# Attention's second pass behind the expert tiles, contexts in halves, first rows loaded earlier

## The diff under test

In layer 0 a pair's second pass stands behind all of its tiles, also in pairs 1 and 2 (and the first pass of pairs 0 to 2 is spread over 34 half steps instead of 22). The eight units of a sequence run in the order 0, 2, 4, 6, 1, 3, 5, 7, and the context is made in two calls of 64 matmuls, the first (CA) behind the sixth unit's scores. In pair 0 the rows of pair 1's first tiles are loaded ahead of the second sequence's stacks. Layer 1 keeps its order.

```diff
@@ -41,6 +41,7 @@
 NSLOT, YSLOT = 8, 4
 
 MADE = (2, 3)
+UNITS = ((0, 2, 4, 6, 1, 3, 5, 7), (0, 1, 2, 3))
 
 EXPERT_STEPS = ({2 + 3 * i: e for i, e in enumerate(range(4, E))}, {1 + 2 * i: e for i, e in enumerate(range(2, E))})
 EARLY_BY = 4
@@ -161,7 +162,7 @@
 
     nu = (8, 4)[n]
     B, C = (lambda b, u: ("B", (b, u))), (lambda b, c: ("C", (b, c)))
-    MT, OUT = (lambda b: ("MT", b)), (lambda b: ("OUT", b))
+    MT, OUT, CA = (lambda b: ("MT", b)), (lambda b: ("OUT", b)), (lambda b: ("CA", b))
     scored = [("A", (b, u)) for b in range(2) for u in range(nu)]
     scored.insert(scored.index(("A", (1, 1))), MT(0))
     made = [("P", k) for k in range(MADE[n])]
@@ -171,8 +172,8 @@
         if it:
             first.remove(("A", (0, 0)))
             head = [("A", (0, 0))]
-        second = [[B(0, 0), B(0, 1)], [B(0, 2), B(0, 3)], [B(0, 4), B(0, 5)], [B(0, 6), B(0, 7)], [C(0, 0)],
-                  [B(1, 0), B(1, 1)], [OUT(0), B(1, 2), B(1, 3)], [B(1, 4), B(1, 5)], [B(1, 6), B(1, 7)], [C(1, 0)]]
+        second = [[B(0, 0), B(0, 1)], [B(0, 2), B(0, 3)], [B(0, 4), B(0, 5), CA(0)], [B(0, 6), B(0, 7)],
+                  [B(1, 0), B(1, 1), C(0, 0)], [B(1, 2), B(1, 3)], [B(1, 4), B(1, 5), OUT(0)], [B(1, 6), B(1, 7), CA(1)], [], [C(1, 0)]]
     else:
         first = [("V", 0)] + scored
         head, first = (made, first) if it == 0 else (first[:3], first[3:])
@@ -181,7 +182,7 @@
     first += [MT(1)] if it == PAIRS - 1 else made[:1] + [MT(1)] + made[1:]
     half_steps = 2 * (tiles + 2)
     tail = TAIL[n]
-    if n == 1 or tiles == STEP_TILES[n]:
+    if n == 1:
         m = half_steps - len(second) - tail
     else:
         m, tail = half_steps, 0
@@ -555,6 +556,11 @@
                             elif kind == "MT":
                                 fill_max(n, it, g)
                             elif kind == "B" and g[1] == NU[n] - 1 and it < PAIRS - 1:
+                                if it == 0 and g[0] == 1:
+                                    all_scattered(sp, n)
+                                    sp.wait_ge(s.zstore, 64)
+                                    for x in plan.pop((0, 0)):
+                                        load_rows(n, *x)
                                 fill_stacks(n, it + 1, g[0])
                         if it == 0 and i - 1 in EXPERT_STEPS[n] and EXPERT_STEPS[n][i - 1] + 2 < E:
                             e = EXPERT_STEPS[n][i - 1] + 2
@@ -564,9 +570,6 @@
                         if it and i % 2:
                             for x in plan.pop((it, i // 2), []):
                                 load_rows(n, *x)
-                    if it == 0:
-                        all_scattered(sp, n)
-                        sp.wait_ge(s.zstore, 64)
                     for at in sorted(x for x in plan if x[0] == it):
                         for x in plan.pop(at):
                             load_rows(n, *x)
@@ -765,10 +768,10 @@
                         act.wait_ge(l.w2_done, buffer_count(n, it, t))
                         act.activation(ah[:, t % 2, :], AT[:], ACT.Copy).then_inc(l.hi_done, 1)
 
-                    def exponentials(b, u):
-
-                        act.wait_ge(l.b_done, 2 * nu * it + nu * b + u + 1)
-                        b2 = 2 * (u % 2)
+                    def exponentials(b, j):
+
+                        act.wait_ge(l.b_done, 2 * nu * it + nu * b + j + 1)
+                        u, b2 = UNITS[n][j], 2 * (j % 2)
                         if n == 0:
                             if not tiles and b == u == 0:
                                 all_scattered(act, n, 1)
@@ -1011,10 +1014,11 @@
                             x_ = nc.tensor.transpose(o[0:h2, t * P:(t + 1) * P], f32(mm[:, b, t, 0:h2]), ident)
                         x_.then_inc(l.m_full, 1)
 
-                    def scores(b, u):
-
-                        i = b * nu + u
-                        if u == 0:
+                    def scores(b, j):
+
+                        i = b * nu + j
+                        u = UNITS[n][j]
+                        if j == 0:
                             pe.wait_ge(s.max_in[b], MAX_IN[n] + 16 * 2 * (it + 1))
                         if i >= 2:
                             pe.wait_ge(l.exp_done, 2 * nu * it + i - 1)
@@ -1022,7 +1026,7 @@
                             pe.wait_ge(l.max_done, 2 * nu * it + 2 * nu - 1 + i)
                         else:
                             pe.wait_ge(s.made_lo, MADE_BASE[n] + MADE[n] * (it + 1) + 2 + i)
-                        q0, b2 = b * SEQ, 2 * (u % 2)
+                        q0, b2 = b * SEQ, 2 * (j % 2)
                         for t in range(2):
                             o = S[:, b2 + t, :]
                             if n == 0:
@@ -1041,12 +1045,12 @@
                                           qst[0:KROWS + 2, 2 * u:2 * u + 2, q0 + t * P:q0 + SEQ], stop=True)
                         x_.then_inc(l.b_done, 1)
 
-                    def context(b, c):
-
-                        o = use_m(f"C{b}{c}")
-                        pe.wait_ge(l.exp_done, 2 * nu * it + nu * b + nu // NC[n] * (c + 1))
+                    def context(b, c, half=1):
+
+                        o = M[:] if n == 0 and half else use_m(f"C{b}{c}")
+                        pe.wait_ge(l.exp_done, 2 * nu * it + nu * b + (nu // NC[n] * (c + 1) if half else nu // 2))
                         if n == 0:
-                            for i in range(4):
+                            for i in (2 * half, 2 * half + 1):
                                 for kt in range(2):
                                     for lo in (0, SEQ):
                                         for g in range(G0):
@@ -1062,7 +1066,8 @@
                                         at = 2 * SEQ * kt + (i % 2) * (SEQ - kt * P)
                                         x_ = acc_(o[32 * i:32 * i + 32, lo + kt * P:lo + SEQ], w,
                                                   pt1[:, 2 * c + i // 2, at:at + SEQ - kt * P], start=(kt == 0 and lo == 0), stop=(kt == 1))
-                        x_.then_inc(l.m_full, 1)
+                        if half:
+                            x_.then_inc(l.m_full, 1)
 
 
                     def weights_at(t):
@@ -1125,6 +1130,8 @@
                                 turn_max(g)
                             elif kind == "B":
                                 scores(*g)
+                            elif kind == "CA":
+                                context(g, 0, 0)
                             elif kind == "C":
                                 context(*g)
                             else:
```

## The computation

```python
xn = _layernorm(x)
x = x + _L0_attn_ref(xn, ...) + _L0_ffn_ref(xn, ...)   # 16 heads of 8, window of 32 to each side; top 2 of 8 experts, gelu
xn = _layernorm(x)
x = x + _L1_attn_ref(xn, ...) + _L1_ffn_ref(xn, ...)   # 8 heads, causal; top 1 of 8 experts, relu
# layer 0 attention, per head and window of keys:
probs = softmax(where(valid, q @ k.T, -inf)); ctx = probs @ v; out = ctx @ Wo.T + bo
# layer 0 experts:
y = gelu(h @ W1[e] + b1[e]) @ W2[e] + b2[e] + x;  out = sum_e gate[e] * y
```

## Baseline

| | before |
|---|---|
| median of 3 runs | 591.68 us |
| profiled execution, its own time | 592.18 us |
| span of its profile | 590.3 us |
| TensorE (PE) busy | 457.9 us, 78% |
| VectorE (DVE) busy | 368.1 us, 62% |
| ScalarE (ACT) busy | 244.6 us, 41% |
| GpSimd (POOL) busy | 142.8 us, 24% |
| mean granted TensorE clock | 0.898 of full speed |

### Profiler output for the unedited kernel

How to read it: one execution, slowest core, us unless ns; L and a number is a source line. 1 busy time by engine, 2 the same in 40 slices (tenths; PEclk the granted TensorE clock), 3 DMA queues, 4 the chain that set the end, 5 groups by cost and what they waited for, 6 DMA issues and landing times.

```text
span 590.3 us, 11965 instructions
## 1 busy us (share of the span) xinstructions
PE 457.9 (78%) x4093; PEld 359.6 (61%) x4094; DVE 368.1 (62%) x866; ACT 244.6 (41%) x428; POOL 142.8 (24%) x145
## 2 busy tenths in 40 slices
PE   1752587879988879988879986658669988998991
PEld 1541475657857758767758764436348767776771
DVE  7686495137762357752467738868657577767664
ACT  2513112434459724457734435322613532451530
POOL 8035775001121111211101234007200110220110
PEclk9965556989999999999999998865899999999997
DMA  8996759330121220132210061086770460352004
GB/s 241 183 47 189 191 153 106 117 91 10 39 97 55 58 69 16 38 103 60 63 45 20 22 192 36 5 208 200 213 152 8 126 153 15 103 138 51 17 17 147
DMA packets 74299, 55.91 MB, mean 95 GB/s; under 512 B 15085, under 2 KB 65656, under 8 KB 74248
## 3 DMA queue, kind: packets, MB, share of 16 engines
q1 hardware_dynamic: 70728, 47.95, 35.5%
q0 software_dynamic: 3520, 7.27, 4.2%
HBM read 32.98 MB, written 21.87 MB: 93 GB/s over the span
## 4 chain that ended last, share of the span: by engine, by line
PE 56%; DVE 22%; DMA 7%; SPq 6%; issue 6%; ACT 3%; POOL 1%; ACTq 0%; DVEq 0%; POOLq 0%
PE S L831 18%; PE XY L831 9%; PE M L831 7%; PE AT L1098 4%; DVE vm L1523 3%; PE HB L1086 2%; SPq L508 2%; PE HB L1090 2%; PE HB L1091 2%; PE HB L1087 2%; DMA wt<-ytok 2%; DVE cn L1523 2%; SPq L457 2%; PE XY L1078 1%; DMA qd<-trr 1%
## 5 line engine op out<-in xcount | busy, mean ns | idle before, releaser
L643 POOL DMA_INDIRECT ytok<-tr x62 | 59.2, 956 | 346.4 <-DVE tr L1546 346.4
L831 PE MATMUL S<-cb 128*128 128x320 bf16 (+2 forms) x448 | 111.5, 302 | 32.5 <-DVE mx L1497 7.7
L831 PE MATMUL S<-kst,qst 96*128 96x160 f32 (+2 forms) x384 | 85.3, 342 | 0.0
L831 PEld LDWEIGHTS S<-cb 128*128 128x128 bf16 x448 | 38.4, 105 | 67.6 <-issue 24.5
L831 PE MATMUL XY<-wt,trr 128*128 x496 | 69.3, 282 | 1.1 <-DVE trr L1533 1.0
L831 PEld LDWEIGHTS S<-kst,qst 96*128 96x128 f32 x384 | 66.3, 227 | 3.7
L831 PE MATMUL S<-qst,kst 98*128 98x320 f32 (+1 forms) x192 | 66.5, 434 | 0.0
L831 PEld LDWEIGHTS XY<-wt,trr 128*128 128x128 f32 x496 | 61.5, 190 | 3.2 <-issue 2.9
L831 PE MATMUL M<-pt,vm 128*32 128x160 f32 (+2 forms) x768 | 47.9, 317 | 16.0 <-DVE cn L1525 7.2
L1544 DVE TENSOR_SCALAR tr<-XY,tr 128x128 f32<-128x128 f32 x62 | 21.7, 350 | 61.5 <-PE XY L831 61.1
L1497 DVE TENSOR_REDUCE mx<-S 128x4 f32<-128x640 f32 x64 | 52.4, 820 | 7.2 <-PE S L831 6.9
(11 more groups left out here) (247 smaller groups left out, 849.9 us busy)
## 6 DMA issues: line engine op xcount, KB each, us to landing
qst<-qd SPq DMA_DIRECT2D x24, 256.0 KB
raw<-in_L_ffn_W SPq DMA_DIRECT2D x16, 256.0 KB, 4.9
raw<-in_L_ffn_w SPq DMA_DIRECT2D x16, 256.0 KB, 3.8
tr<-xbuf SPq DMA_DIRECT2D x62, 65.0 KB, 2.1
kst<-kd SPq DMA_DIRECT2D x24, 128.0 KB
qst<-qd SPq DMA_DIRECT2D x96, 32.0 KB
wt<-ytok SPq DMA_DIRECT2D x12, 256.0 KB, 4.6
xbuf<-trr SPq DMA_DIRECT2D x1, 2496.0 KB, 20.4
```

What stands on the lines that cost most here:

```text
L643: pool.indirect_dma_start(ytok[n], bass.IndirectOffsetOnAxis(ap=xrow[:, k, P:P + 1].bitcast(I32), axis=0), ys[:, t % YSLOT, :], None).then ...
L831: return mm_(o, w, x, start=start, stop=stop, skip_group_check=True)
```

## Expected

The prediction took TensorE to set the time in layer 0. Its terms, -6 + 10 + 2 - 4 + 1 = +3 us, less perhaps 3 us at later hand-overs, gave about 592 us; it predicted 591 us, range 581 to 602 us.

## On the chip

Change in run time: -0.63%.

| | before | after |
|---|---|---|
| median, 20 runs each | 592.79 us | 588.90 us |
| range | 586.90 to 596.38 us | 584.74 to 591.19 us |
| ratio of after to before, 95% interval | | 0.9937 (0.9914 to 0.9960) |
| profiled execution, its own time | 592.18 us | 584.95 us |
| span of its profile | 590.3 us | 583.0 us |

A forecast was written before the change was run, and what follows sets the result against it.

The forecast's parts named there:

- Only idle time can move: Layer 0, TensorE: the change removes no arithmetic, so only TensorE's idle time can change.
- The second pass alone leaves 2 us idle where the mixed one left 5.3 us, so the reordering brings 3 us a pair: Looped pairs 1 and 2, second pass behind the tiles: less TensorE idle time, -3 us a pair, -6 us for two.
- Thin tile steps cost 5 us a pair: Looped pairs' tiles: first-pass items spread thinner, 0.3 us more for each of 17 steps, +10 us for two pairs.
- The exponential behind the query store costs 1 us a pair: Looped pairs: the fourth unit's exponential stands right behind the store of projected queries, +1 us a pair, estimated without a row.
- Pair 0's end brings 4 us: End of pair 0: half a context behind the last exponential and rows loaded ahead of the stacks, -4 us.
- 34 steps instead of 22 cost pair 0 1 us: Pair 0's first pass: spread over more steps, it overlaps less with the expert weights, +1 us.
- The two later hand-overs bring 3 us: Hand-overs after pairs 1 and 2: no tile stands between context and next pair, perhaps -3 us together.
- The last pair changes nothing: Last pair of layer 0: it keeps its layout and its end follows the expert rows, so no change.

## Looking back

### Why the prediction was right on the time, and which of its steps failed

The main cause of the outcome: cutting each context in halves saves 1.6 to 1.8% of the time, 7 to 10 us between medians, and placing the second pass of pairs 1 and 2 behind their tiles gives 1.0 to 1.6% back. With the halves alone the kernel took 581.59 us, a ratio to before of 0.982; with everything but that placement 580.96 us (0.984); with the whole change 588.90 us (0.994); with the whole change but the first rows loaded late 589.38 us (0.998); and with the change but whole contexts 596.11 us (1.010). The prediction was 591 us in a range of 581 to 602 us, a change of no note. Its sum was +3 us for the reordering, the two later hand-overs included, and -3 us for pair 0, so 592 us, of which it named 591; measured was a gain of 3.9 us. In the traces pairs 1 and 2 became 2.9 us longer together, and pair 0's second pass and hand-over 4.9 us shorter. So the signs of both parts held, and the total lies in its range; several steps did not hold, and that the total came so close is in part luck.

- **Only idle time can move.** Nearly. TensorE's busy time is 457.9 us before and 461.4 us after, for the same arithmetic: the mean granted clock fell from 0.898 to 0.887, and the prediction put the clock at nothing. The rest of the differences between the layouts are idle stretches.
- **The second pass alone leaves 2 us idle where the mixed one left 5.3 us, so the reordering brings 3 us a pair.** The size was nearly right (3.7 to 1.0 us for the second pass itself, so 2.7 us; the 5.3 us were read over a stretch that began 5 us earlier), its cause was not, and this is the step that failed. It gave to the placement what belongs to the halves: in the mixed layout with halves the same stretch is 0.8 to 0.9 us idle, and with the pass alone but whole contexts 4.0 us. Placement alone won nothing, and with halves there was nothing left for it to win. In the mixed stretch it was the halves that took TensorE's waits for exponentials from 2.1 to 0.2 us and those for the normalised context from 1.5 to 0.3 us.
- **Thin tile steps cost 5 us a pair.** Right in kind, too large in size. Idle time of pair 1's tile stretch went from 5.5 to 8.1 us, +2.7 us; against the mixed layout with halves (6.1 us) it is +2 us. With layer 0's pairs 1 and 2 written out instead of looped that stretch was 5.2 us idle, so much of it is tied to looped code.
- **The exponential behind the query store costs 1 us a pair.** Not seen. TensorE waits for ScalarE in pair 1's second pass for 1.0 us in all, in four waits of at most 0.3 us, where the term wanted one wait of 1 us; no run separates it further.
- **Pair 0's end brings 4 us.** Right in size: 4.3 us in the second pass and 0.6 us at the hand-over. The second pass took 26.4 us before, at a granted clock of 0.88, and 22.1 us after, at 0.92; with the halves alone it took 22.7 us at 0.89, so the halves are 3.7 us of it and the clock is a part of the rest. With the rows late again TensorE waited 4.14 us for them and the hand-over grew by 2.1 us. Why the early rows brought 0.5% in the reordered layout and nothing that shows beside mixed tiles stays open; the intervals are as wide as the effect.
- **34 steps instead of 22 cost pair 0 1 us.** Not seen: with 22 steps it took 0.6 us more up to the first normalisation, which is less than the 2.2 us by which that moment differs between profiles with 34 steps, and the totals agree (ratios 0.9946 and 0.9937). The second pass behind 34 steps ran at the higher clock, 22.1 us at 0.92 against 22.9 us at 0.88.
- **The two later hand-overs bring 3 us.** They brought 1.0 us. Between pairs 2 and 3 it fell from 6.8 to 5.3 us, but between pairs 1 and 2, where the loop turns, it grew from 7.7 to 8.2 us. TensorE stood still there for 3.1 us, which went when the pairs were written out, and the granted clock was 0.79 in the 8.2 us, where it had been 1.00 before.
- **The last pair changes nothing.** Held: 286.7 and 287.5 us from its start to the end.

Two wrong terms of opposite sign, too much cost for thin steps and too much gain at hand-overs, are part of why the total came out, and that part is luck.

One cost of mixing was missed, and it turned out to matter little. ScalarE loads a new function table whenever it goes from the experts' gelu to the exponential and back. In pair 1 of the kernel before (timeline of ScalarE; columns: start, us, work):

```profile
182.73 1.28 ACT L760 ACT_TABLE_LOAD   x1
...
184.64 1.28 ACT L778 ACT_TABLE_LOAD   x1
...
189.62 1.28 ACT L760 ACT_TABLE_LOAD   x1
```

Behind the tiles pair 1 needs one such load for its whole second pass:

```profile
179.40 1.28 ACT L781 ACT_TABLE_LOAD   x1
```

Twelve fewer loads take 15.4 us off ScalarE (12 x 1.28), and its busy time fell by 14.6 us. The Trainium skill, "ScalarE: Activation LUTs", section "Table sets: the hidden batching unit", advises to batch activations by set, all of one before all of the other; this change does that in layer 0. That section counts a switch as about 2.7 us; in this trace it is the load of 1.28 us alone, with the activations ahead of it and behind it following within 0.02 us, and the measurement decides. The runs show that following the rule did not make this kernel faster: with the loads of the mixed layout kept, TensorE waited 0.2 us for exponentials in its mixed stretch, since ScalarE had the time to spare (25.3 of 31.9 us busy). The 2.1 us that it waited there before the change went with the halves and not with the loads.

The profiled execution of before was 6 us late in its setup, before any line that the change acts on, in a way that no other profile of the study repeats. Why is open, and so is whether most executions of that kernel have it: this one's time, 592.18 us, lies at the kernel's median, and no second trace of it was kept. The delay lies in pair 0's length and in the span. The medians and the lengths of pairs 1 and 2 carry the reading, and in pair 0 the second pass and the hand-over. If the delay is usual, some of what the halves gain against the kernel before is not theirs; the comparison of halves with whole contexts in the new layout (588.90 and 596.11 us), whose two profiles have no such delay, does not depend on it.

### What to carry to other kernels

When a change bundles a finer cut with a new order, ask what the finer cut does in the old order: here half contexts filled the very gaps for which the order was changed, and the new order only took filler away from the tile steps. A load or switch saved on an engine that is not the limit pays what the limiting engine waited for it, not what the load lasts. The hand-over between two rounds of a loop stood still longer than the same hand-over written out, so read a written-out pair and a looped pair apart before counting on a saving there.

### What the runs showed of the hardware

- Where a loop of two rounds turns, TensorE stood still for 2.6 us in the kernel before, 3.1 us in the changed kernel, 3.15 us with pairs 1 and 2 mixed and 2.7 us with the halves alone. In the changed kernel written out, 1.4 us of waiting for the normalisation were left of it; in the kernel before, the hand-over from pair 2 to pair 3, where no round follows, had a gap of 1.9 us, so there at most 0.7 us are the turn's. Writing layer 0's two looped pairs out, with no other change, brought the kernel from a ratio to before of 0.994 to 0.978, more than the gap itself: the tile stretch of pair 1 lost 2.9 us of idle time as well.
- Behind the 3.1 us of standstill the granted clock fell to 0.50 (1.2 GHz) between 206.5 and 209 us, 0.79 over the 8.2 us of the hand-over, and one matmul of the expert layer took 0.79 us instead of 0.49 us. Written out, the same hand-over ran at a granted clock of 1.00 (2.4 GHz). The Trainium skill, "TensorE: Matmul & The Clock Gate", section "Loop structure matters more than you think", says that the loop nest decides whether matmuls stay warm. The runs agree only in part: in the kernel before, the clock stayed at 1.00 behind the loop's turn and its 2.6 us of standstill, and in the written-out kernel the hand-over from pair 2 to pair 3, which has no loop, ran at 0.76. What decides between the two stays open.
- 64 matmuls of a half context took 2.31 us and the 128 of a whole one 4.5 to 4.6 us: cutting it cost nothing.
